# Two-layer graph kernel: ranks inside the sorting pass by broadcast rows, and the edge networks' second matrix applied to a sum

## The diff under test

In the sorting pass, source and destination numbers are turned once into rows in HBM (ahead of the histogram); each chunk loads them and TensorE spreads them over the partitions by matrices that select one row. ScalarE makes the transposed one-hots from the spread numbers (absolute difference, then relu), and copies the table of places in f32; two of its three bf16 parts are read as the upper halves of f32 values. VectorE counts earlier edges of the same source by a compare with an accumulated sum, one for each tile, over the tiles of the group up to its own; the tile histograms `p_hist`, `p_same` and the masked matmuls are gone. Gated features go to a buffer `h_gated`, and records are assembled at group 2 and not at group 3. In the attention stage VectorE adds relu and soft part, the second matrix is the stationary operand of two matmuls, ScalarE adds its bias as it copies the result, and seven transposes bring it to edge order.

```diff
 # histogram, ahead of the counts
+                for a, field in enumerate((k.lo_b, k.hi_b, k.dst_in)):
+                    for b, (j0, j1) in enumerate(halves):
+                        wait(pe, s_rows, 2 * a + b - 1)
+                        for j in range(j0, j1):
+                            w = min(P, NT - j * P)
+                            last = nc.tensor.transpose(p_turned[b][0:w, (j - j0) * P:(j - j0 + 1) * P], field[:, j * P:j * P + w], k.identb[:])
+                        last.then_inc(s_turned, 1)
 # sorting pass, SyncE
+                        wait(sp, s_dst, (n - 1) * GROUPS)
+                        sp.dma_start(fields[b][:], k.field_rows[:, bass.ds(n * P * T, P * T)]).then_inc(s_fields[b], 16)
 # sorting pass, TensorE: look
-                        for part in range(3):
-                            nc.tensor.matmul(both, at, k.parts[qb][:, part, :, :], start=(part == 0), stop=False)
-                        for e in range(j):
-                            nc.tensor.matmul(to, at, hist[qb][:, e, :], start=False, stop=False)
-                        last = nc.tensor.matmul(to, earlier[qb][:, j, :], k.hi_hot[b][:, :, g * G + j], start=False, stop=True)
+                        for e, part in enumerate((upper(k.table[qb]), upper(table_rest[qb]), table_low[qb][:])):
+                            last = nc.tensor.matmul(p_look[qb][:, j * 2 * HI:(j + 1) * 2 * HI], lo_hot_t[qb][:, j * P:(j + 1) * P], part,
+                                                    start=(e == 0), stop=(e == 2))
 # sorting pass, TensorE: body (transposes, p_hist, p_dst and p_same of four tiles each give way to)
+                            rows = fields[b][:, g * G * P:(g * G + m) * P]
+                            wait(pe, s_lo_away, q)
+                            nc.tensor.matmul(p_lo[:, 0:m * P], k.select[:, LO, :], rows, start=True, stop=True).then_inc(s_lo, 1)
+                            wait(pe, s_ranked, q)
+                            nc.tensor.matmul(p_src[:, 0:m * P], k.select[:, NODE, :], rows, start=True, stop=True).then_inc(s_src, 1)
                             wait(pe, s_dst_hot, q)
+                            nc.tensor.matmul(p_dst[:, 0:m * P], k.select[:, TO, :], rows, start=True, stop=True).then_inc(s_dst, 1)
+                            pe.wait_ge(s_table, q + 1)
...
 # sorting pass, ScalarE
+                def lo_one_hot(q, b, g):
...
+                    nc.scalar.copy(k.table[qb][:, 0, :], p_place[:, 0:HI]).then_inc(s_table, 1)
...
+                    nc.scalar.activation(lo_away[qb][:, 0:m * P], p_lo[:, 0:m * P], ACT.Abs, bias=k.minus_number[:]).then_inc(s_lo_away, 1)
...
+                    nc.scalar.activation(lo_hot_t[qb][:, 0:m * P], lo_away[qb][:, 0:m * P], ACT.Relu, bias=k.ones[:, 0:1], scale=-1.0).then_inc(s_lo_hot, 1)
                 def gated(n, i, b, g):
                     if g == 0:
-                        wait(act, s_sent[b], SCATTERED * i)
+                        wait(act, s_ready, n - 1)
...
-                        nc.scalar.activation(rec[b][:, t, H0:REC], h_dst[b][:, t, :], ACT.Copy, scale=rec[b][:, t, GATE:GATE + 1])
+                        last = nc.scalar.activation(h_gated[b][:, t, :], p_h[qb][:, j * D:(j + 1) * D], ACT.Copy, scale=gate[b][:, t:t + 1])
                 def assemble(n, i, b):
-                    nc.scalar.copy(place[b][:], place_all[:, cols])
+                    wait(act, s_sent[b], SCATTERED * i)
...
+                    nc.scalar.copy(rec[b][:, :, GATE], gate[b][:])
+                    act.wait_ge(s_gated, n * GROUPS + GROUPS)
+                    nc.scalar.copy(rec[b][:, :, H0:REC], h_gated[b][:])
...
-                            if g == 3 and not at_start(i, b):
+                            if g == 2 and not at_start(i, b):
                                 assemble(n - 1, i - 1 + b, 1 - b)
 # sorting pass, VectorE
-                            c.mark(nc.vector.tensor_copy(parts[:, 0, :], p_place[:, 0:HI]))
+                            dve.wait_ge(s_table, q + 1)
+                            c.mark(v.tensor_tensor(table_rest[qb][:, 0, :], k.table[qb][:, 0, :], upper(k.table[qb])[:, 0, :], ALU.subtract))
...
+                            dve.wait_ge(s_src, q + 1)
...
+                            for j in range(m):
+                                t = g * G + j
+                                first = j * (j + 1) // 2
+                                last = v.scalar_tensor_tensor(
+                                    same_before[:, first:first + j + 1, :].rearrange("p g e -> p (g e)"), p_src[:, 0:(j + 1) * P],
+                                    k.src_f[:, bass.ds(n * T + t, 1)], k.before[:, (G - 1 - j) * P:G * P], ALU.is_equal, ALU.mult,
+                                    accum_out=rank[b][:, t:t + 1])
+                            last.then_inc(s_ranked, 1)
...
-                            nc.vector.tensor_tensor(
-                                earlier[qb][:, 0:m, :], p_same[:, 0:m * P].rearrange("p (g e) -> p g e", e=P),
-                                bc(k.less_b[:], 1, m), ALU.mult).then_inc(s_earlier, 1)
 # attention, TensorE
-                        pe.wait_ge(s_soft, n + 1)
+                        pe.wait_ge(s_ssp, n + 1)
+                        for j, (c0, c1, groups) in enumerate(halves):
+                            wait(pe, s_net_copied, 2 * n + j)
+                            nc.tensor.matmul(p_a[:, 0:c1 - c0], k.w2_t[:], relu[:, c0:c1], start=True, stop=True).then_inc(s_net, 1)
                         wait(pe, s_value, n)
-                        for j, (c0, c1, groups) in enumerate(halves):
-                            nc.tensor.matmul(p_w[:, c0:c1], k.ones[0:1, :], b2_row[:, c0 // EC:c1 // EC, :].rearrange("p t o -> p (t o)"), start=True, stop=False)
-                            for g in range(c0 // P, c0 // P + groups):
-                                to = p_w[:, g * P:(g + 1) * P]
-                                nc.tensor.matmul(to, relu[:, g * P:(g + 1) * P], k.w2_t[:], start=False, stop=False)
-                                last = nc.tensor.matmul(to, soft[:, g * P:(g + 1) * P], k.w2_t[:], start=False, stop=(g == c0 // P + groups - 1))
+                        pe.wait_ge(s_net_copied, 2 * n + 2)
+                        for g in range(GROUPS):
+                            last = nc.tensor.transpose(p_w[:, g * P:(g + 1) * P], net_t[:, g * P:(g + 1) * P], k.ident[:])
                         last.then_inc(s_w, 1)
 # attention, ScalarE
+                def networks_end(n):
+
+                    wait(act, s_w, n)
+                    for j, (c0, c1, _) in enumerate(halves):
+                        act.wait_ge(s_net, 2 * n + j + 1)
+                        nc.scalar.activation(net_t[:, c0:c1], p_a[:, 0:c1 - c0], ACT.Identity, bias=k.b2_c[:]).then_inc(s_net_copied, 1)
...
                     nc.scalar.activation(factor[:, D:QW, :], drop[:], ACT.Exp).then_inc(s_exp, 1)
+                    if not at_end(i, b):
+                        networks_end(n + 1)
 # attention, VectorE
+                def activated(n):
+                    dve.wait_ge(s_soft, n + 1)
+                    nc.vector.tensor_tensor(relu[:], relu[:], soft[:], ALU.add).then_inc(s_ssp, 1)
...
                     nc.vector.tensor_tensor(by_head, by_head, bc(nets[:, :, HD:EC], 2, NH), ALU.mult).then_inc(s_value, 1)
+                    if not at_end(i, b):
+                        activated(n + 1)
                     dve.wait_ge(s_exp, n + 1)
```

More of the change, by code:

```diff
@@ L57 @@
 SCATTERED = 16 * T
+LO, NODE, TO = 0, 1, 2
+COLS = -(-NT // P)
+LAST_COLS = NT - (COLS - 1) * P
 WEIGHTS = ["rel", "att_w", "att_b", "W_w", "W_b", "k_w", "q_w", "v_w", "kn_w1", "kn_b1", "kn_w2",
@@ L187, in setup @@
         h = tile("h0", [P, HI, D])
-        mean, std, gate, gate_r = (tile(n, [P, HI]) for n in ("mean0", "std0", "gate", "gate_r"))
+        mean, std = (tile(n, [P, HI]) for n in ("mean0", "std0"))
         a_r = tile("a_r", [P, 2, D])
@@ L195, in setup @@
         q_fold = bank("q_fold")
[L196 to L200, removed]
+        s_pad, s_edges, s_x, s_small, s_w, s_pool = (
+            sem(n) for n in ("s_pad", "s_edges", "s_x", "s_small", "s_w", "s_pool"))
+        s_var, s_std, s_h, s_table, s_dve = (
+            sem(n) for n in ("s_var0", "s_std0", "s_h0", "s_table0", "s_dve0"))
+        SPANS, BASES, FOLDED = 1, 2, 3
+        small, loaded = 10, 8 * G + 3 + 6 * NH
         span = tile("span", [P, 2, CHUNKS])
@@ L209, in setup @@
         p_base = bank("p_base")
-        s_span, s_spanned, s_based, s_base, s_h3 = (sem(n) for n in ("s_span", "s_spanned", "s_based", "s_base", "s_h3"))
+        s_for_pe, s_from_pe = (sem(n) for n in ("s_for_pe", "s_from_pe"))
         with nc.Block() as block:
@@ L253, in _ @@
                     for p0 in range(0, P, EC):
-                        for c0, w1, w2, b1 in ((0, k.kn_w1, k.kn_w2, k.kn_b1), (HD, k.vn_w1, k.vn_w2, k.vn_b1)):
```

(150 more changed lines are left out.)

165 lines of the change are left out of this document (68 added, 97 removed).

## The computation

```python
def ssp(x): return softplus(x) - log(2)
h = relu(layernorm(x))
gate = sigmoid(concat(h[src], rel[edge_type]) @ att_w + att_b)          # layer 0
x = x + tanh(segment_sum(gate * h[dst], src) @ W_w.T + W_b)
h = relu(layernorm(x))                                                  # layer 1, 4 heads of 16
keys, queries, values = (grouped_lin(h, w) for w in (k_w, q_w, v_w))
W_k = lin(ssp(lin(edge_attr, kn_w1, kn_b1)), kn_w2, kn_b2)              # 32 -> 16 -> 16, for each edge
W_v = lin(ssp(lin(edge_attr, vn_w1, vn_b1)), vn_w2, vn_b2)
qk = sum(queries[src] * lin(W_k * keys[dst], kl_w, kl_b))
alpha = segment_softmax(qk, src)
aggr = segment_sum(alpha * lin(W_v * values[dst], vl_w, vl_b), src)
x = x + lin(ssp(lin(h, cen_w, cen_b) + aggr), out_w, out_b)
```

## Where the time went without the edit

| | us |
|---|---|
| median of three runs | 5584.8 |
| the profiled execution's own time | 5585.1 |
| its span in the trace | 5582.8 |
| DVE busy | 3593.8 (64%) |
| POOL busy | 3316.0 (59%) |
| PE busy | 3032.9 (54%) |
| ACT busy | 2445.0 (44%) |
| indirect scatters (x1612) | 1612.9 busy |
| indirect gathers (x1612) | 1525.0 busy |

### Profiler output for the unedited kernel

The page is one execution under the profiler, slowest core; times in us unless marked ns, Lnnn a source line. Parts: engine busy times, 40 slices in busy tenths (PEclk is TensorE's granted clock), DMA queues, the critical chain, the costliest instruction groups (busy, mean ns, idle before and its releaser), DMA issues. The chain is left out here.

```text
span 5582.8 us, 93760 instructions
## 1 busy us (share of the span) xinstructions
PE 3032.9 (54%) x31759; PEld 2521.8 (45%) x31760; DVE 3593.8 (64%) x6570; ACT 2445.0 (44%) x5029; POOL 3316.0 (59%) x3386
## 2 busy tenths in 40 slices
PE   1966656556556565565377764444444444444435
PEld 1865555556555555555377742222222222222224
DVE  6976666666666666666477725666666666666664
ACT  0044444444434444444122235556565665656643
POOL 0046666666666666666700037777777777777752
PEclk9987777777777777777566655555555555555555
DMA  5021222212222222221566324444444444444420
GB/s 64 0 72 65 74 72 67 74 64 75 73 65 74 73 66 74 71 68 62 126 126 123 78 59 131 119 119 126 128 118 118 118 125 127 118 118 118 126 71 22
DMA packets 651114, 497.92 MB, mean 89 GB/s; under 512 B 556547, under 2 KB 565379, under 8 KB 651056
## 3 DMA queue, kind: packets, MB, share of 16 engines
q1 hardware_dynamic: 509120, 240.52, 17.4%
q0 software_dynamic: 108640, 196.86, 11.7%
q10 hardware_dynamic: 33296, 59.81, 3.0%
HBM read 286.61 MB, written 210.32 MB: 89 GB/s over the span
## 5 line engine op out<-in xcount | busy, mean ns | idle before, releaser
L518 POOL DMA_INDIRECT records<-rec,place x1612 | 1612.9, 1001 | 1087.3 <-ACTq L637 614.4
L1210 POOL DMA_INDIRECT got_a<-kv_table,idx_a x1612 | 1525.0, 946 | 527.5 <-issue 474.8
L743 DVE TENSOR_TENSOR earlier<-p_same,less_b 128x512 bf16<-128x512 f32 x434 | 281.6, 649 | 555.1 <-PE p_same L585 551.9
L539 PE MATMUL p_look<-parts,lo_hot_t 128*128 128x98 bf16 x4836 | 502.4, 240 | 129.9 <-DVE earlier L743 129.8
L1370 DVE TENSOR_TENSOR add_a<-got_a,wide 128x1664 f32<-128x1664 f32 x62 | 185.8, 2997 | 561.4 <-ACT wide L1282 561.4
L1225 PE MATMUL p_a<-ident,flat_attr 128*128 128x128 f32 x434 | 124.0, 434 | 772.0 <-ACT flat_attr L1262 729.9
L585 PE MATMUL p_same<-lo_hot_t 128*128 128x128 bf16 x1612 | 194.2, 252 | 522.3 <-ACT lo_hot_t L647 522.3
L539 PEld LDWEIGHTS p_look<-parts,lo_hot_t 128*128 128x128 bf16 x4836 | 398.5, 116 | 140.6 <-DVE earlier L743 140.5
L725 DVE TENSOR_SCALAR dst_hot<-p_dst,number 128x512 bf16<-128x512 f32 x434 | 308.7, 711 | 220.4 <-PE p_dst L573 217.8
L623 ACT ACTIVATE rec<-h_dst,rec 128x64 f32<-128x64 f32 x1612 | 432.6, 337 | 40.2
L1225 PEld LDWEIGHTS p_a<-ident,flat_attr 128*128 128x128 f32 x434 | 75.1, 214 | 811.5 <-issue 697.6
(11 more groups left out here) (339 smaller groups left out, 9987.5 us busy)
## 6 DMA issues: line engine op xcount, KB each, us to landing
sums<-packed_a ACTq DMA_DIRECT2D x62, 936.0 KB, 4.1
q_starts<-zero_q SPq DMA_DIRECT2D x62, 884.0 KB
rec_r<-records SPq DMA_DIRECT2D x124, 442.0 KB
qin<-q_starts SPq DMA_DIRECT2D x62, 884.0 KB, 6.8
attr_a<-records SPq DMA_DIRECT2D x62, 442.0 KB, 5.0
records<-rec,place POOLq DMA_INDIRECT x1612
got_a<-kv_table,idx_a POOLq DMA_INDIRECT x1612
stage<-in_edge_attr SPq DMA_DIRECT2D x61, 416.0 KB
```

Of the source, the lines that this page charges most:

```text
L518: nc.gpsimd.indirect_dma_start(k.records, bass.IndirectOffsetOnAxis(ap=place[b][:, t:t + 1], axis=0), rec[b][:, t, :], None).then_inc(s_se ...
L539: nc.tensor.matmul(both, at, k.parts[qb][:, part, :, :], start=(part == 0), stop=False)
L743: nc.vector.tensor_tensor(earlier[qb][:, 0:m, :], p_same[:, 0:m * P].rearrange("p (g e) -> p g e", e=P), bc(k.less_b[:], 1, m), ALU.mult). ...
L1210: nc.gpsimd.indirect_dma_start(got[b][:, t, :], None, k.kv_table, bass.IndirectOffsetOnAxis(ap=idx[b][:, t:t + 1], axis=0)).then_inc(s_got ...
```

## Expected

The prediction took GpSimd's 33.7 us a chunk as the sorting pass's floor, with VectorE perhaps keeping it at 35 us. Saving 3.5 us over 62 chunks: 5585 - 215 + 12 = about 5385 us; it predicted 5390, range 5310 to 5540 us.

## On the chip

The kernel now needs 4.2% less time.

| | before | after |
|---|---|---|
| median | 5584.6 us (8 runs, 5582.7 to 5586.5) | 5349.5 us (8 runs, 5348.5 to 5352.6) |
| ratio | | 0.958, 95% interval 0.9569 to 0.959 |
| span in the trace | 5582.8 us | 5347.2 us |
| DVE busy | 3593.8 us | 4011.5 us |
| POOL busy | 3316.0 us | 3374.1 us |

What follows compares the result with a forecast made beforehand.

Steps and rivals of the forecast that it cites:

- GpSimd's pace: Sorting pass: GpSimd's scatters at 1.005 us plus 0.29 us of issue, 33.7 us a chunk, become the floor.
- the new buffer for the gated features: Sorting pass: gating into its own buffer and assembling one group earlier takes ScalarE's 12 us wait a chunk out of the loop.
- VectorE's part: Sorting pass: VectorE, busy 25 us a chunk, gains net 0.8 us a group, about 31; with TensorE waits, 33 to 36.
- VectorE's wait for TensorE's spread rows: Sorting pass: each group waits for TensorE's two broadcasts after the previous ranks, estimated 0.3 to 0.6 us.
- the four compare-and-sum instructions: Sorting pass, VectorE: new instructions over 128 to 512 elements for each group of four tiles, estimated 1.9 us for the four.
- The strongest way to slower: Sorting pass: accumulating compares cost twice the estimate, VectorE needs 40 us a chunk, time 5690 us; chance of slower 0.11.
- The turning of the fields: Ahead of the histogram: turning the fields costs about 12 us, a rough guess with no row behind it.
- the term: Attention stage: hardly moves, as gathers fill 97% of it and VectorE adds while idle; 0 us, give or take 15.

## Review

### Why the prediction was right, and where it was off

**Main cause.** The prediction said that the sorting pass was held above GpSimd's pace because ScalarE handed a chunk's records over only after it had waited for the scatters of an earlier chunk. That was right, and it is the whole gain: in the kernel before, with the records assembled one group earlier and nothing else changed, the time fell from 5587.5 to 5325.5 us, and the sorting pass from 2368.4 to 2111.3 us; with the old order put back into the changed kernel it rose to 5680.0 us (one run), with a gap of 6.0 us in GpSimd's work at each chunk. The prediction also counted on the new buffer for the gated features, to take that wait out of the loop. It was not needed: with the order alone changed ScalarE still waits 9 us a chunk for the scatters, but after the hand-over. The new ranks, spread numbers and gated buffer brought nothing in time: the full change, at 5349.5 us, is slower than the early hand-over alone by about 24 us (the two were timed apart; the kernel before took 5584.6 us beside the first and 5587.5 us beside the second, so the gap is no smaller). In the traces these lie in the first scatter (6.3 us later), the sorting pass (10.3 us longer) and the attention stage (13.2 us longer, of which the end gives 4.2 back).

**Size of the gain.** The terms of the prediction, 5585 - 215 + 12, give 5382 us, 33 us above the measured 5349.5, and it named 5390. Nearly all of that is the sorting pass: it was to fall from 38.5 to 35 us a chunk, 215 us in all, and fell from 38.2 to 34.2, 246.8 us. What was mis-sized is VectorE's part. The prediction added 0.3 to 0.6 us a group for VectorE's wait for TensorE's spread rows; VectorE waited 3.7 us for them in 600 us, over 100 groups, because TensorE's two matmuls run while VectorE still works on the lookups of the older group (in one group they ended at 1304.42 us, and VectorE came to their result at 1304.45). VectorE's work was put at 31 us a chunk, and it was busy 30.9, but not by the working given: the four compare-and-sum instructions of a group took 2.18 us and their accumulator reads 0.33, not 1.9 in all, while the durations of VectorE's rows in the 600 us add up to 649 us against 539.9 busy (before: 463 against 390.4), so more of them overlap. The right total is in part luck. So VectorE stayed under GpSimd's pace, which alone sets the 34.2 us. The strongest way to slower, compares at twice the estimate, did not come about: they came to 1.3 times of it.

**Ahead of the histogram.** The turning of the fields was guessed at 12 us. The sorting pass's first one-hot starts 3.1 us later than before, and ScalarE's copies of the turned rows lie at 111 to 117 us, where it had nothing to do before. The first scatter came 2.7 us later, since the earlier hand-over also helps the first chunk.

**Attention.** The prediction said that the stage would not move, since gathers filled 97% of it, and counted 0 us, give or take 15. The time was inside that, 13.1 us longer in the stage and 4.2 us shorter behind it, but what happened was not foreseen, so that the term was near is luck. VectorE's new addition of relu and soft part reads both inputs from SBUF, and a gather that GpSimd begins while it runs is stretched past its end: 58 gathers took 1.63 us on average and not 0.94. GpSimd was busy 38.5 us longer with gathers (1563.5 us, not 1525.0). Its idle time before them fell by 25.8 us (from 527.5 to 501.7), since before it waited 50.9 us for the next chunk's indices, and after only 12.9 us (13.7 us of the difference are merely booked as issue); the rest is the 13 us. When the addition took one input from PSUM, the stretching was gone (mean gather 947 ns, not 967) and the wait for indices returned (51.0 us): the stage became 7 us shorter, and the time stayed at 5348.9 us. With the attention layer of before it was 5347.8 us. So the change of the attention layer costs 7 to 9 us by the traces and nothing that the times resolve.

The Trainium skill, SBUF — State Buffer, section "SBUF: two separate sides", says that VectorE and GpSimd share one pair of ports, held by whoever starts first until its instruction ends, and that a VectorE instruction with two SBUF inputs takes it against a GpSimd instruction that reads SBUF. The runs agree: with two SBUF inputs 58 of the 60 gathers that started inside an addition were stretched; with one input in PSUM a single gather was, in the first chunk, which kept two; and of the 123 gathers that started inside the 2.98 us product, whose second input lies in PSUM, none took over 0.95 us. That a gather reads its indices through that pair no run shows.

### What to carry to other kernels

When an engine idles between batches, look at what stands in program order ahead of the instruction that releases it: here one condition, moved by one group, was worth 262 us, more than the whole rewrite that contained it. Time such an order change alone before crediting what comes with it. When two engines run a stage at nearly the same pace, taking away one's delay shows up as the other's wait; look for both before pricing either.

### What the runs showed of the hardware

- In the sorting pass one scatter a chunk is stretched, to as much as 2.6 us from 0.96, in all kernels: the one that starts under the first of VectorE's two bf16 one-hot comparisons (1.88 and 0.82 us, both inputs in SBUF), 59 scatters before, 60 after and 60 with the early hand-over alone. It cost 1.11 us a chunk before, 1.40 after and 1.24 with the early hand-over alone (busy time of all scatters above 1,612 x 0.958 us, over 62 chunks), and it is why GpSimd's mean is 1.00 to 1.01 us and not 0.96. That the comparisons cause it is read from the timing; no run took them away.
- TensorE's granted clock from 1200 to 1800 us was 0.73 before, 1.00 (2.4 GHz) after, and 0.50 (1.2 GHz) in the changed kernel with the old order, which has the same TensorE instructions. The window of the last (busy us and instructions of PE, PEld, DVE, ACT and POOL, then clock, DMA share and GB/s):

```profile
1200.00:1800.00 600.00, 369.90 (x3065) 223.44 (x3064) 467.93 (x1470) 302.01 (x887) 394.66 (x394) 0.50 0.21 69
```

It is not shown that the longer idle times lowered it: from 100 to 200 us, in the histogram, which the two kernels share and where TensorE was busy 84.3 and 84.4 us, the clock was already 1.00 in one and 0.60 in the other. Nor did it cost time: in the profile, which models the ends of matmuls, the lookup matmuls took 0.28 us on average at 1.00 and at 0.50, and three executions of the changed kernel with a mean clock of 0.525 or 0.526 took 5348.5 to 5349.6 us, the other seven, at 0.745 to 0.748, 5348.6 to 5352.6 us. The kernel before with the early hand-over alone stayed at 0.75 in this stretch and was the fastest of all, so the clock was not what gave the time.
